# Attention of a fused two-layer kernel: block-diagonal keys, row maxima written on the chip, second scores 11 steps behind the first

## The chip, the cores and the metric

The kernel runs on one core of a Trainium2 chip, as one program with one launch. The metric is the device time of that program in microseconds (us). The kernel before takes 644.16 us (median of three runs, 643.35 to 644.80). One execution was profiled; its own time was 644.96 us, of which 643.2 us are the span from the first to the last instruction of the trace.

The engines are named as in the profile: PE is TensorE's matrix products and PEld its weight loads, DVE is VectorE, ACT is ScalarE, POOL is GpSimd, and SP is SyncE, which issues most of the DMAs (SPq in the rows).

## The reference

Two layers work on an activation `x` of 8 batches x 256 tokens x 128 features in float32. Layer 0 has an attention and a mixture of 32 experts; layer 1 has a linear attention and a slot-based mixture. Only layer 0's attention is touched. After normalisation and modulation of the input, it is

```
Q = einsum('bsd,hdk->hbsk', q, W_query)      # 16 heads of 8 features
K = einsum('bsd,hdk->hbsk', q, W_key)
V = einsum('bsd,hdv->hbsv', q, W_val)
attn  = softmax(einsum('hbqk,hbnk->hbqn', Q, K) / sqrt(8), axis=-1)
heads = einsum('hbqn,hbnv->hbqv', attn, V)
out   = einsum('hbqv,hve->bqe', heads, W_out)
```

so for each batch there are 16 heads, each with a 256 x 256 table of scores.

## The kernel before

The program has five stages one after the other, with a barrier of all engines between them: `prepare` (modulation, weights, first normalisation), `attention`, `experts`, `linear_attention`, `slots`. The change lies in `attention` and in what `prepare` does for it.

*Stacks.* To keep float32 accuracy on products that round their operands, Q and K are split in a rounded part and a remainder (`qk_hi` by ACT, L628; `qk_lo` by DVE, L482). Each head gets a stack of rows in which products of the parts line up: three parts of 8 rows, and two further rows for the row maximum, padded to 32. The parts come from other partitions, so they go through DRAM: SP writes six pieces to `stacks` (`write_stacks`, L396 and L399) and reads them back (`read_stacks`, L408 and L410). Before, queries are block-diagonal: `qblk` holds four heads' queries in four blocks of 32 rows with zeros elsewhere, and `ks` holds the four heads' keys below one another. The reads come in two halves of eight heads.

*Two rounds of scores.* A batch has 16 steps `k`; a step is one group of four heads, one block of 128 rows and two of the four heads. In the first round PE forms scores with queries on the partitions (`scores`, L735) into a ring of two PSUM banks, and DVE takes row maxima (L583). DVE negates and splits the maxima (`negate`, L506 and L508), PE transposes them (L749), ACT copies them to `mt` (L633), and SP carries them with four small DMAs for each half into the two extra rows of `qblk` (L418), against rows of ones in `ks`. In the second round (`shifted`, L759) PE forms the scores transposed, with the maximum already subtracted, and ACT takes the exponential (L640). `products` (L770) multiplies these by the values in eight chunks a batch, each of four products that use 32 columns of the array side by side; a column of ones among the values gives the sum. `us` (L647) copies the result, `heads` (L783) transposes it back, DVE divides (L495, L497), then come a transpose (L789), the output weights (L796) and the residual (L513).

*Order.* All engines run the same windows, one for each batch and two more to drain: window `b` does the first round of batch `b`, the second round and products of `b-1` (by the list `SHIFTS`), and output of `b-2`. Inside a window each engine's order is written out by `if ... k == n`. The ring makes first scores of step `k` wait for the maxima of step `k-2`; exponentials hold second scores back in the same way. Projection of the next batch (L722 to L724) is at step 3, and its split at steps 5 (ACT) and 6 (DVE). In windows 8 and 9, `late` prepares the experts' weights at the rate of one part a step: PE transposes (L814), ACT rounds (L652), DVE takes the remainder (L519).

On DVE in window 0, applying the normalisation of batch 2 (L66, step 5) waits for POOL's `rstd`, which POOL computes behind a product of output weights and gates (L378); that product waits for a DMA.

Of the kernel before, what the change touches and what calls it, by code (L numbers as in the profile page):

```python
# [17 lines left out]
HB = 4  # L18
HG = H // HB
STACK = P // HB  # L20
M_ROW = 3 * DK
# [18 lines left out]
def row_constants():  # L40

    return np.ascontiguousarray((np.arange(P) % DK < 2).astype(np.float32)[:, None])
# [30 lines left out]
def network(nc, A, out):  # L73
    with ExitStack() as ctx:
# [20 lines left out]
        T["rows"] = sb("rows", [P, 1])  # L95
# [30 lines left out]
        stacks = nc.dram_tensor("stacks", (2, H, STACK, S), F32, kind="Internal").ap()  # L126
# [4 lines left out]
        prepare(nc, T, A, loads, sems)  # L131
        attention(nc, T, A, loads, gate_rows, stacks, sems)
# [11 lines left out]
def prepare(nc, T, A, loads, sems):  # L144


    with ExitStack() as own:
        def tmp(name, shape, dt=F32):
# [7 lines left out]
        wk = tmp("wk", [P, H, DK])  # L156
        sgn = tmp("sgn", [P, 4, B])
# [6 lines left out]
                       "whi", "wlo", "g_ps", "g_rows", "pad"] +  # L164
                 ["f_" + n for n in NORM_SEMS], own)

        with nc.Block() as block:
# [17 lines left out]
            def _(pool):  # L185
# [10 lines left out]
                for w in (T["down_hi"], T["down_lo"]):  # L196
                    nc.gpsimd.memset(w[:, EP, :].bitcast(F32), 0.0).then_inc(s["pad"], 1)
                norm_pool_rstd(nc, pool, s, "f", TB, T, T["norm"], 1)

            @block.scalar  # L200
            def _(act):
                act.dma_start(wq[:, :, :], A["L0_attn_W_query"].rearrange("h d k -> d h k")).then_inc(s["wqkv"], 16)
                act.dma_start(wk[:, :, :], A["L0_attn_W_key"].rearrange("h d k -> d h k")).then_inc(s["wqkv"], 16)
                act.dma_start(T["wv"][:, :, :], A["L0_attn_W_val"].rearrange("h d k -> d h k")).then_inc(s["wqkv"], 16)
                act.dma_start(T["rows"][:, :], A["rows"]).then_inc(s["wqkv"], 16)
                act.wait_ge(s["small"], 64)
                nc.scalar.activation(cs[:, :, :], c[:, :, :], ACT.Silu).then_inc(s["cs"], 1)
                act.wait_ge(s["wqkv"], 4 * 16)
                for j, w in enumerate((wq, wk)):
                    nc.scalar.activation(T["wqk_hi"][:, j, :], w[:, :, :].rearrange("p h k -> p (h k)"), ACT.Copy).then_inc(s["whi"], 1)  # L210

            @block.vector
            def _(dve):

                dve.wait_ge(s["const"], 5)
                nc.vector.tensor_copy(T["ones_r"][:, :], T["ones"][:, :]).then_inc(s["const"], 1)
                dve.wait_ge(s["ct_ps"], 1)
                nc.vector.tensor_copy(ct[:, :, :], ps[0][:, 0:2 * B]).then_inc(s["ct"], 1)
                dve.wait_ge(s["whi"], 2)
                for j, w in enumerate((wq, wk)):  # L220
                    nc.vector.tensor_tensor(T["wqk_lo"][:, j, :], w[:, :, :].rearrange("p h k -> p (h k)"),
                                            T["wqk_hi"][:, j, :].bitcast(F32), ALU.subtract).then_inc(s["wlo"], 1)
# [47 lines left out]
def attention(nc, T, A, loads, gate_rows, stacks, sems):  # L270
# [3 lines left out]
    with ExitStack() as own:  # L274
        def tmp(name, shape, dt=F32):
# [8 lines left out]
        ks = [tmp(f"ks{i}", [P, HG, S], F32R) for i in range(2)]  # L284
        qblk = [tmp(f"qblk{i}", [P, HG, HB, S], F32R) for i in range(2)]
        vaug = [tmp(f"vaug{i}", [P, TB, H, STACK]) for i in range(2)]
        mx = tmp("mx", [P, TB, HG, HB])
        nm = tmp("nm", [P, TB, HG, HB, 2])
        mt = [tmp(f"mt{i}", [2 * HB, 2, S]) for i in range(2)]
        pt = tmp("pt", [P, 2, TB, HB, S])  # L290
        us = tmp("us", [P, HG, S])
# [12 lines left out]
        rows = [pt[:, 0, 0, k, :] for k in range(2)]  # L304
# [13 lines left out]
                 ["ht_ps", "ht", "ht_hi", "ht_lo", "v_ps", "v", "qk_ps", "qk_hi", "qk_lo", "row_q", "row_k", "row_out", "stack_out", "stack0", "stack1", "max",  # L318
                  "s_ps", "nm_hi", "nm", "mt_ps", "mt", "mblk0", "mblk1", "st_ps", "pt", "pv", "us", "ut_ps", "rec", "o",
                  "ot_ps", "ots", "xo", "x1", "zero0", "zero1", "vinit", "vone"], own)  # L320
# [1512 lines left out]
```

## Time and profile before

| | |
|---|---|
| median of three runs | 644.16 us |
| profiled execution, its time / its span | 644.96 / 643.2 us |
| busy in the span | PE 530.8, DVE 389.0, ACT 295.3, POOL 146.4 us |
| `prepare` and the read of batch 0 | 0 to 37.6 us |
| attention windows 0 to 7 | 37.6 to 191.0 us |
| windows 8 and 9, with the experts' weights | 191.0 to 221.5 us |
| experts, linear attention, slots | 221.5 to 643.2 us |

A window is counted here from PE's first score product of a batch to that of the next. A busy share alone does not tell what a stage is bound by: the ends of matrix products are modelled in the profile, and products overlap, so it is of more use to see when the next one starts. Bracketed text in a row of the timeline is idle time of that engine before it, and what ended it. The column PEclk is the share of TensorE's full clock that was granted.

### The profile page before, as it was taken

How to read it: one execution, taken by the hardware profiler on the slowest of the kernel's cores; microseconds unless marked ns; L12 is line 12 of the kernel's file. 1: busy time of each engine (PE TensorE's matmuls, PEld its weight loads, DVE VectorE, ACT ScalarE, POOL GpSimd, SP SyncE). 2: the span in 40 equal slices, each digit the busy share in tenths (PEclk: the TensorE clock that was granted, in tenths of full speed). 3: DMA queues.
4: the chain of work that ended last, by engine and by line, in shares of the span. 5: the costliest groups of instructions: out<-in, count | busy, mean ns of one | idle time of the engine just before them, and what ended most of it. 6: DMA issues, size and time to landing. Idle time of an engine off the chain costs nothing. (4 is left out here: it accounts for less than half of the span.)

```text
span 643.2 us, 9659 instructions
## 1 busy us (share of the span) xinstructions
PE 530.8 (83%) x3162; PEld 407.1 (63%) x3162; DVE 389.0 (60%) x1062; ACT 295.3 (46%) x509; POOL 146.4 (23%) x169
## 2 busy tenths in 40 slices
PE   2335999999997579979999999778836899999985
PEld 1234565566654367867768788546725788888874
DVE  0535777777767566767786966545643455555541
ACT  1101766666667345635646454332302345554552
POOL 1402101110001007436564466422120011110000
PEclk9995999999999879979999999858956799999999
DMA  9452433234304000000000000000000000000002
GB/s 219 107 158 86 112 100 102 77 109 118 102 17 133 7 11 1 1 1 0 2 0 1 1 1 2 1 0 1 1 1 0 0 2 2 0 0 1 2 4 62
DMA packets 37565, 24.78 MB, mean 39 GB/s; under 512 B 13626, under 2 KB 36244, under 8 KB 37524
## 3 DMA queue, kind: packets, MB, share of 16 engines
q1 hardware_dynamic: 30754, 24.08, 13.5%
q10 hardware_dynamic: 6770, 0.20, 0.6%
q8 instruction: 21, 0.34, 0.2%
q14 instruction: 20, 0.16, 0.1%
HBM read 16.38 MB, written 7.62 MB: 37 GB/s over the span
## 5 line engine op out<-in xcount | busy, mean ns | idle before, releaser
L583 DVE TENSOR_REDUCE a_mx<-a_ring 128x2 f32<-128x512 f32 x128 | 85.6, 688 | 37.7 <-PE a_ring L735 37.6
L951 POOL TENSOR_TENSOR e_aw_lo<-e_aw,e_aw_hi 128x512 fp32r<-128x512 f32 x68 | 88.4, 1306 | 68.7 <-ACT e_aw_hi L1102 68.5
L640 ACT ACTIVATE a_pt<-a_st 128x512 f32<-128x512 f32 x128 | 72.4, 594 | 36.6 <-PE a_st L759 35.6
L735 PE MATMUL a_ring<-a_ks,a_qblk 128*128 128x256 f32 x256 | 64.5, 340 | 22.3 <-DMA a_ks<-stacks 11.5
L735 PEld LDWEIGHTS a_ring<-a_ks,a_qblk 128*128 128x128 f32 x256 | 43.0, 206 | 44.6 <-issue 16.6
L1029 DVE TENSOR_TENSOR e_su<-e_sg,e_u 128x512 f32<-128x512 f32 x68 | 46.6, 685 | 39.9 <-PE e_u L1160 25.3
L1097 ACT ACTIVATE e_sg<-e_g 128x512 f32<-128x512 f32 x68 | 40.4, 594 | 54.9 <-PE e_g L1160 54.9
L1102 ACT ACTIVATE e_aw_hi<-e_aw 128x512 fp32r<-128x512 f32 x68 | 42.4, 627 | 26.0 <-DVE e_aw L1038 24.3
L759 PE MATMUL a_st<-a_qblk,a_ks 128*128 128x512 f32 x128 | 48.7, 411 | 1.4 <-DMA a_qblk<-a_mt 1.4
L1038 DVE TENSOR_TENSOR e_aw<-e_su,e_w 128x512 f32<-128x512 f32 x64 | 44.0, 688 | 9.1 <-PE e_w L1169 3.1
L770 PE MATMUL a_u<-a_pt,a_vaug 128*32 128x256 f32 x512 | 40.9, 391 | 0.4 <-ACT a_pt L640 0.4
L1728 PE MATMUL s_mb<-w,s_hid 128*128 128x128 f32 x256 | 30.0, 275 | 0.7 <-ACT s_hid L1694 0.7
L1728 PEld LDWEIGHTS s_mb<-w,s_hid 128*128 128x128 f32 x256 | 29.2, 192 | 1.1 <-ACT s_hid L1694 1.1
L1178 PE MATMUL e_y<-e_aw_hi,down_hi 128*128 128x512 f32 x68 | 27.2, 400 | 3.2 <-POOL e_aw_lo L951 3.2
L1158 PE MATMUL e_u<-e_h_hi,gu_hi 128*128 128x512 f32 x68 | 28.3, 417 | 1.8 <-DVE e_su L1029 1.8
L66 DVE TENSOR_SCALAR h<-x,mv,rstd 128x128 f32<-128x128 f32 (+1 forms) x64 | 22.4, 420 | 11.5 <-POOL rstd L59 11.5
L1158 PE MATMUL e_g<-e_h_hi,gu_hi 128*128 128x512 f32 x68 | 29.4, 432 | 0.0
L57 POOL TENSOR_TENSOR veps<-mv,eps 128x2 f32<-128x2 f32 (+1 forms) x24 | 5.6, 235 | 103.2 <-DVE mv L51 103.1
L1160 PE MATMUL e_u<-e_h_hi,gu_lo 128*128 128x512 f32 x68 | 27.9, 410 | 0.0
L1160 PE MATMUL e_g<-e_h_hi,gu_lo 128*128 128x512 f32 x68 | 27.7, 408 | 0.0
L1159 PE MATMUL e_u<-e_h_lo,gu_hi 128*128 128x512 f32 x68 | 27.7, 408 | 0.0
L1159 PE MATMUL e_g<-e_h_lo,gu_hi 128*128 128x512 f32 x68 | 27.7, 407 | 0.0
(315 smaller groups left out, 1167.7 us busy)
## 6 DMA issues: line engine op xcount, KB each, us to landing
stacks<-a_qk_hi SPq DMA_DIRECT2D x32, 128.0 KB, 2.4
a_qblk<-stacks SPq DMA_DIRECT2D x64, 64.0 KB, 1.9
a_ks<-stacks SPq DMA_DIRECT2D x16, 256.0 KB, 2.8
stacks<-a_qk_lo SPq DMA_DIRECT2D x16, 128.0 KB, 2.4
a_qblk<-a_mt SPq DMA_DIRECT2D x64, 4.0 KB
out_dram<-x SPq DMA_DIRECT2D x1, 896.0 KB, 4.6
p_wmod<-in_L_wmod_dram SPq DMA_DIRECT2D x2, 384.0 KB
wln_b<-n_L_ffn_expert_gate_dram SPq DMA_DIRECT2D x1, 512.0 KB, 10.6
```

The costliest lines, as they stand in the source:

```text
L583: nc.vector.tensor_reduce(mx[:, qt, g, 2 * ip:2 * ip + 2], ring[k % 2][:, :, :], AX.X, ALU.max).then_inc(s["max"], 1)
L640: nc.scalar.activation(pt[:, g % 2, nt, 2 * ip:2 * ip + 2, :], st[k % 2][:, :, :], ACT.Exp, scale=ATTN_SCALE).then_inc(s["pt"], 1)
L735: last = nc.tensor.matmul(ring[k % 2][:, a, :], qblk[par][:, g, 2 * ip + a, qt * P:(qt + 1) * P], ks[par][:, g, :], start=True, stop=True)
L759: nc.tensor.matmul(st[k % 2][:, :, :].rearrange("p a n -> p (a n)"), ks[par][:, g, nt * P:(nt + 1) * P], qblk[par][:, g, 2 * ip:2 * ip + 2 ...
L951: nc.gpsimd.tensor_tensor(aw_lo[:, n % HL, :], aw[:, n % AW, :], aw_hi[:, n % HL, :].bitcast(F32), ALU.subtract).then_inc(s["aw_lo"], 1)
L1029: nc.vector.tensor_tensor(su[:, n % SU, :], sg[:, n % 2, :], u_ps[n % 2][:, :], ALU.mult).then_inc(s["su"], 1)
L1038: nc.vector.tensor_tensor(aw[:, n % AW, :], su[:, n % SU, :], w_ps[p % 2][:, :], ALU.mult).then_inc(s["aw"], 1)
L1102: nc.scalar.activation(aw_hi[:, n % HL, :], aw[:, n % AW, :], ACT.Copy).then_inc(s["aw_hi"], 1)
L1158: nc.tensor.matmul(d, T["gu_hi"][:, j, p, :], x_hi, start=True, stop=False)
L1159: nc.tensor.matmul(d, T["gu_hi"][:, j, p, :], x_lo, start=False, stop=False)
L1160: nc.tensor.matmul(d, T["gu_lo"][:, j, p, :], x_hi, start=False, stop=True).then_inc(s[done], 1)
L1728: last = nc.tensor.matmul(mb[:, k * P:(k + 1) * P], hid[:, j, k * P:(k + 1) * P], T["w2"][:, j, :], start=(j == 0), stop=(j == HC - 1))
```

## The change

Keys become block-diagonal instead of queries, in stacks of 24 rows a head, so four heads take 96 rows; rows 96 to 111 are for the maxima of all eight heads of a half, and a constant pattern of ones in `kblk` picks the right pair of rows. `scores` is now one product of 96 rows and 512 columns; `shifted` is two of 128 rows and 256 columns. PE's transpose puts the maxima at partitions 96 to 111 at once, and ACT writes them straight into the query stack `qs`; the small DMAs and `mt` are gone. `read_stacks` is one read of five DMAs. Zeros and ones of the big tiles, which live from `prepare` on, are set there. `products` works on a group of four heads at a time with eight products; two groups share one half of `u`, since the value weights of odd and even groups start 16 columns apart, so `us` is half as wide and `heads` has two transposes instead of four. Second scores run 11 steps behind the first: five in the same window, 11 in the next. Several steps move to other places.

```diff
-STACK = P // HB
-M_ROW = 3 * DK
+STACK = 3 * DK
+M_ROW = HB * STACK
+MAXES = 2 * 2 * HB
+QUAD = P // HB
...
+                nc.gpsimd.memset(T["nm"][:, :, :], 0.0).then_inc(s["zero"], 1)
+                for i in range(2):
+                    nc.gpsimd.memset(T["vaug"][i][:, :], 0.0).then_inc(s["vinit"], 1)
+                nc.gpsimd.memset(T["kblk"][0][0:M_ROW, :, :, :].bitcast(F32), 0.0).then_inc(s["zero"], 1)
...
                 norm_pool_rstd(nc, pool, s, "f", TB, T, T["norm"], 1)
+                nc.gpsimd.memset(T["kblk"][1][0:M_ROW, :, :, :].bitcast(F32), 0.0).then_inc(s["zero"], 1)
...
-        SHIFTS = [[], [0, 1], [], [2, 3]] + [[k] for k in range(4, 8)] + [[], [8, 9]] + [[k] for k in range(10, 16)]
+        LAG = HALF + 3
+
+        def value_weights(b, g, nt, i):
+
+            start = (nt * H + HB * g + i) * QUAD + (0 if g % 2 else QUAD // 2)
+            return vaug[b][:, start:start + QUAD]
...
-                nc.gpsimd.memset(qblk[1][:, :, :, :].bitcast(F32), 0.0).then_inc(s["zero1"], 1)
...
+                def read_stacks(b, par):
+
+                    sp.wait_ge(s["stack_out"], STACK_OUT * (b + 1))
+                    need(sp, s["st_ps"], 16 * (b - 1))
+                    rows = stacks[:, :, :].rearrange("(k g i c) d s -> k i (c d) g s", k=2, g=HG, i=HB)
                     for i in range(HB):
+                        sp.dma_start(kblk[par][i * STACK:(i + 1) * STACK, :, i, :].bitcast(F32), rows[1, i]).then_inc(s["stack"], 16)
+                    sp.dma_start(qs[par][0:M_ROW, :, :].bitcast(F32),
+                                 stacks[0:3 * H, :, :].rearrange("(g n) d s -> (n d) g s", g=HG)).then_inc(s["stack"], 16)
...
-                def maxima(b, half, par):
-
-                    sp.wait_ge(s["mt"], 2 * b + half + 1)
-                    for i in range(HB):
-                        r = i * STACK + M_ROW
-                        sp.dma_start(qblk[par][r:r + 2, 2 * half:2 * half + 2, i, :].bitcast(F32),
-                                     mt[half][2 * i:2 * i + 2, :, :]).then_inc(s[f"mblk{half}"], 16)
...
+                    nc.scalar.activation(qs[par][M_ROW:M_ROW + MAXES, 2 * half:2 * half + 2, :],
+                                         ma[M_ROW:M_ROW + MAXES, 0:S].unsqueeze(1).to_broadcast([MAXES, 2, S]), ACT.Copy).then_inc(s["mt"], 1)
...
-                    for a in range(2):
-                        last = nc.tensor.matmul(ring[k % 2][:, a, :], qblk[par][:, g, 2 * ip + a, qt * P:(qt + 1) * P],
-                                                ks[par][:, g, :], start=True, stop=True)
+                    nc.tensor.matmul(ring[k % 2][:, :, :].rearrange("p a n -> p (a n)"), qs[par][0:M_ROW, g, qt * P:(qt + 1) * P],
+                                     kblk[par][0:M_ROW, g, 2 * ip:2 * ip + 2, :].rearrange("p a n -> p (a n)"),
+                                     start=True, stop=True).then_inc(s["s_ps"], 1)
...
+                    for nt in range(TB):
+                        for i in range(HB):
+                            last = nc.tensor.matmul(u[i * QUAD:(i + 1) * QUAD, half, :], value_weights(par, g, nt, i),
+                                                    pt[:, g % 2, nt, i, :], start=(g % 2 == 0 and nt == 0),
+                                                    stop=(g % 2 == 1 and nt == TB - 1), skip_group_check=True)
...
+                        if back and k < LAG:
+                            shifted(b - 1, k + 16 - LAG, 1 - par)
+                        if front and k >= LAG:
+                            shifted(b, k - LAG, par)
+                        if back and k % 4 == 0:
+                            products(b - 1, k // 4, 1 - par)
```

On PE in a window, from the products of a batch on (`a_ring` are first scores, `a_st` second scores, `a_u` products with the values), before:

```order
L770 MATMUL a_u<-a_pt,a_vaug 32x256 x4
L733 REGISTER_ALU
L735 MATMUL a_ring<-a_ks,a_qblk 128x256 x2
L759 MATMUL a_st<-a_qblk,a_ks 128x512
L733 REGISTER_ALU
L735 MATMUL a_ring<-a_ks,a_qblk 128x256 x2
L759 MATMUL a_st<-a_qblk,a_ks 128x512
L770 MATMUL a_u<-a_pt,a_vaug 32x256 x4
```

and of the changed kernel, from the end of one window into the next (`a_ma<-ident,a_nm` is the transpose of the maxima):

```order
L739 MATMUL a_ring<-a_kblk,a_qs 128x512
L762 MATMUL a_st<-a_qs,a_kblk 128x256 x2
L774 MATMUL a_u<-a_pt,a_vaug 32x256 x8
L739 MATMUL a_ring<-a_kblk,a_qs 128x512
L762 MATMUL a_st<-a_qs,a_kblk 128x256 x2
L744 REGISTER_ALU
L748 REGISTER_ALU
L752 MATMUL a_ma<-ident,a_nm 128x128 x2
```

The value products stand in groups of eight instead of four, half as often, and first and second scores have exchanged their shapes.

On DVE in window 0, from the tile for batch 0 on (`h` is the normalised input of batch 2, `a_qk_lo` the remainder of batch 1), before:

```order
L611 MEMSET a_qblk 128x4096
L583 TENSOR_REDUCE a_mx<-a_ring 128x2 x2
L48 BN_STATS stats<-x 128x6 x2
L51 BN_AGGR mv<-stats 128x2 x2
L583 TENSOR_REDUCE a_mx<-a_ring 128x2 x2
L489 COPY a_vaug<-a_ma 128x32x8
L583 TENSOR_REDUCE a_mx<-a_ring 128x2 x2
L66 TENSOR_SCALAR h<-x,mv,rstd 128x128 x2
L583 TENSOR_REDUCE a_mx<-a_ring 128x2
L482 TENSOR_TENSOR a_qk_lo<-a_qk,a_qk_hi 128x512
```

and of the changed kernel in the same window:

```order
L587 TENSOR_REDUCE a_mx<-a_ring 128x2 x6
L490 TENSOR_TENSOR a_qk_lo<-a_qk,a_qk_hi 128x512
L587 TENSOR_REDUCE a_mx<-a_ring 128x2
L495 COPY a_vaug<-a_ma 128x32x8
L587 TENSOR_REDUCE a_mx<-a_ring 128x2
L512 TENSOR_SCALAR a_nm<-a_mx 128x2x8
L514 SCALAR_TENSOR_TENSOR a_nm<-a_mx,a_nm 128x2x8
L587 TENSOR_REDUCE a_mx<-a_ring 128x2
L55 BN_STATS stats<-x 128x6 x2
L58 BN_AGGR mv<-stats 128x2 x2
L587 TENSOR_REDUCE a_mx<-a_ring 128x2 x3
L73 TENSOR_SCALAR h<-x,mv,rstd 128x128 x2
```

The remainder of batch 1 now stands ahead of the normalisation of batch 2, which has moved from step 5 to step 11, and statistics from step 1 to step 8.

On SP, from the last load of a weight in window 0 on (`stacks` is the DRAM buffer), before:

```order
L466 DMA a_slot<-in_L_ffn_slot_embeds_dram 128x4x128
L396 DMA stacks<-a_qk_hi 16x8x256 x4
L399 DMA stacks<-a_qk_lo 16x8x256 x2
L408 DMA a_qblk<-stacks 32x2x256 x4
L410 DMA a_ks<-stacks 128x2x256
L418 DMA a_qblk<-a_mt 2x2x256 x4
L408 DMA a_qblk<-stacks 32x2x256 x4
L410 DMA a_ks<-stacks 128x2x256
L418 DMA a_qblk<-a_mt 2x2x256 x4
```

and of the changed kernel:

```order
L474 DMA a_slot<-in_L_ffn_slot_embeds_dram 128x4x128
L432 DMA stacks<-a_qk_hi 16x8x256 x4
L432 DMA stacks<-a_qk_lo 16x8x256 x2
L440 DMA a_kblk<-stacks 24x4x256 x4
L441 DMA a_qs<-stacks 96x4x256
```

A batch has 11 DMAs instead of 24; what was read in two halves comes in one, and the last of the five is of 96 x 4 rows of 1 KB where it was 128 x 2.

## Rows read from the trace of the kernel before

**Rows 1.** Busy time by window (us; stretch, length, engines, granted clock, DMA share, GB/s).
```profile
37.64:61.54 23.90, 12.49 (x48) 9.63 (x48) 12.27 (x26) 2.17 (x4) 3.91 (x4) 0.67 0.48 132
99.87:119.08 19.21, 17.87 (x147) 11.45 (x147) 14.54 (x33) 12.45 (x24) 1.62 (x3) 1.00 0.35 99
137.36:155.22 17.86, 17.69 (x150) 11.34 (x146) 14.47 (x34) 12.41 (x25) 1.62 (x3) 1.00 0.37 105
172.82:190.96 18.14, 17.30 (x146) 10.63 (x143) 13.61 (x30) 11.22 (x22) 0.00 (x0) 1.00 0.12 32
190.96:221.51 30.55, 22.74 (x175) 13.29 (x172) 19.89 (x54) 18.22 (x37) 2.21 (x3) 0.97 0.24 71
```

**Rows 2.** Timeline in window 0 (start us, us, engine, line, operation).
```profile
44.75 2.49 SPq L396 DMA_DIRECT2D stacks<-a_qk_hi  x4
48.87 2.34 POOL L378 TENSOR_TENSOR wo_b<-wo_b,wo 128x1024 f32<-128x1024 f32 x1 [15.53 <-DMA wo_b<-gate_rows]
52.24 0.60 DVE L66 TENSOR_SCALAR h<-x,mv,rstd 128x128 f32<-128x128 f32 x2 [8.24 <-POOL rstd L59]
53.36 0.68 DVE L482 TENSOR_TENSOR a_qk_lo<-a_qk,a_qk_hi 128x512 fp32r<-128x512 f32 x1
```

**Rows 3.** Timeline of SP's DMA issues in the window that starts at 137.36.
```profile
144.69 2.51 SPq L396 DMA_DIRECT2D stacks<-a_qk_hi  x4
147.25 1.26 SPq L399 DMA_DIRECT2D stacks<-a_qk_lo  x2
150.28 1.72 SPq L408 DMA_DIRECT2D a_qblk<-stacks  x4
152.04 0.43 SPq L410 DMA_DIRECT2D a_ks<-stacks  x1
```

**Rows 4.** DMA issues of the key reads (KB each, median us from issue to landing).
```profile
a_ks<-stacks SPq DMA_DIRECT2D x16, 256.0 KB, 2.8
```

**Rows 5.** Timeline of POOL and DVE ahead of window 0.
```profile
17.93 0.71 POOL L59 TENSOR_TENSOR rstd<-veps,neg_half 128x2 f32<-128x2 f32 x1
20.05 0.58 DVE L66 TENSOR_SCALAR h<-x,mv,rstd 128x128 f32<-128x128 f32 x2
24.92 3.51 POOL L369 MEMSET a_qblk<- 128x4096 f32 x1
29.38 3.47 DVE L611 MEMSET a_qblk<- 128x4096 f32 x1 [0.80 <-issue]
```

**Rows 6.** Timeline of PE around one chunk of value products and a transpose.
```profile
125.16 0.39 PE L759 MATMUL a_st<-a_qblk,a_ks 128*128 128x512 f32 x1
125.38 0.40 PE L735 MATMUL a_ring<-a_ks,a_qblk 128*128 128x256 f32 x2
125.62 0.39 PE L759 MATMUL a_st<-a_qblk,a_ks 128*128 128x512 f32 x1
125.94 0.64 PE L770 MATMUL a_u<-a_pt,a_vaug 128*32 128x256 f32 x8
126.51 0.30 PEld L735 LDWEIGHTS a_ring<-a_ks,a_qblk 128*128 128x128 f32 x2 [0.41 <-DVE a_mx L583]
126.87 0.57 PEld L783 LDWEIGHTS a_mb<-ident,a_us 128*128 128x128 f32 x4
127.41 0.30 PEld L735 LDWEIGHTS a_ring<-a_ks,a_qblk 128*128 128x128 f32 x2
```

**Rows 7.** The page's group of value products (count | busy us, mean ns | idle before).
```profile
L770 PE MATMUL a_u<-a_pt,a_vaug 128*32 128x256 f32 x512 | 40.9, 391 | 0.4 <-ACT a_pt L640 0.4
```

**Rows 8.** Timeline of PE in `late`, products of 64, 128 and 32 rows in turn.
```profile
210.54 0.22 PE L819 MATMUL a_ring<-ident,a_shu 64*128 64x64 f32 x1
210.70 0.30 PE L820 MATMUL a_ring<-ident,a_shd 128*64 128x128 f32 x1
210.93 0.24 PE L821 MATMUL a_ring<-ident,a_gw 32*128 32x32 f32 x1
```

More of the change, by code:

```diff
@@ L1 @@
+import itertools
 from contextlib import ExitStack
@@ L40, in row_constants @@
 def row_constants():
-    return np.ascontiguousarray((np.arange(P) % DK < 2).astype(np.float32)[:, None])
+    rows = np.zeros((P, HG, HB), np.float32)
+    for g, i in itertools.product(range(HG), range(HB)):
+        r = M_ROW + (g % 2) * 2 * HB + 2 * i
+        rows[r:r + 2, g, i] = 1.0
+    return np.ascontiguousarray(rows)
 def norm_vector_stats(nc, dve, s, name, x_tiles, N, n):
@@ L676, in window @@
                             nc.scalar.activation(ots[:, :], mb[:, 0:S], ACT.Copy).then_inc(s["ots"], 1)
-                        if front and k == 11:
-                            maxima(b, 0)
-                        if back and k == 10:
-                            products(b - 1, 0)
-                        for n in SHIFTS[k]:
-                            if back:
-                                exponentials(b - 1, n)
+                        if front and k == 10:
+                            maxima(b, 0, par)
+                        if back and k == 13:
+                            products(b - 1, 1)
+                        if nxt2 and k == 14:
+                            modulated(b + 2, par)
+                        if back and k < LAG:
+                            exponentials(b - 1, k + 16 - LAG)
+                        if front and k >= LAG:
+                            exponentials(b, k - LAG)
                         if isinstance(b, int) and b >= B:
@@ L746, in maxima @@
                         pe.wait_ge(s["mt"], 2 * b + 1)
-                    for g in range(2):
-                        for t in range(TB):
-                            last = nc.tensor.transpose(ma[0:2 * HB, g * S + t * P:g * S + (t + 1) * P],
-                                                       nm[:, t, 2 * half + g, :, :].rearrange("p i l -> p (i l)"), T["ident"][:, :])
+                    for t in range(TB):
+                        last = nc.tensor.transpose(ma[:, t * P:(t + 1) * P], nm[:, t, :], T["ident"][:, :])
                     last.then_inc(s["mt_ps"], 1)
@@ L781, in heads @@
                         pe.wait_ge(s["o"], TB * b + t)
-                    for g in range(HG):
-                        last = nc.tensor.transpose(mb[:, g * P:(g + 1) * P], us[:, g, t * P:(t + 1) * P], T["ident"][:, :])
+                    for half in range(2):
+                        last = nc.tensor.transpose(mb[:, half * P:(half + 1) * P], us[:, half, t * P:(t + 1) * P], T["ident"][:, :])
                     last.then_inc(s["ut_ps"], 1)
@@ L858, in window @@
                             pe.wait_ge(later["wo_b"], 1)
-                        if tail and k == 13:
+                        if tail and k == 10:
                             project_out(b - 2)
+                        if nxt2 and k == 13:
+                            transposed(b + 2)
+                        if back and k == 15:
+                            heads(b - 1, 0)
                         if isinstance(b, int) and b >= B:
```

249 lines of the change are left out of this document (110 added, 139 removed).

## The prediction

> **What bounds the kernel now.** I read the busy time by window first, since everything the change touches lies in windows 0 to 9. In windows 1 to 6 the first scores of two batches stand 17.6 to 19.2 us apart; PE is busy for nearly all of it (17.69 of 17.86 us) where DVE has 14.47 and ACT 12.41 [rows 1]. PE sets these windows, with one reservation: a window of 19.21 us holds as much work (147 products' records against 150, PE 17.87 us), and the difference of 1.35 us is idle time at its start, waiting for the key stack. So a chain of DMAs stands close behind PE.
>
> Window 0 is another case: 23.90 us with PE and DVE busy for half of it, at a granted share of 0.67, so mostly at the lower of the clock's two levels. The timeline shows one hole: DVE waits 8.24 us for POOL's `rstd`, which stands behind `wo_b`, which waits for a DMA; and the remainder of batch 1 comes behind that on DVE, at 53.36, though its other half was written from 44.75 on [rows 2].
>
> Then I read SP's issues of a window: 7.33 us after the window's start (137.36) the first writes go out, the second pair ends at 148.51, reads begin at 150.28, the keys are issued at 152.04 [rows 3] and land 2.8 us later [rows 4], at 154.8, just ahead of the next window at 155.22.
>
> **The change part by part.** All sums are against the profiled execution's 644.96 us, 0.80 above the median of the runs.
>
> *Ahead of window 0.* POOL now also clears the second key tile inside `prepare`, behind `rstd`, which ends at 18.64. A clear of 4096 elements takes 3.51, so POOL ends at 22.15 where DVE ended the stage at 20.63 [rows 5]: up to +1.5, less if `rstd` comes earlier, since ACT no longer waits for the one-column `rows` at the end of its DMA queue. The other clears come ahead of POOL's wait for DVE, where POOL idles. Against that, DVE's clear (29.38 to 32.85), for which the reads of batch 0 waited, goes, and the patterned copy in its place holds up nothing before the first maximum. And the read is whole instead of half: +1.0, by the estimate below. Sum between -1.0 and +2.5; I take +0.4, so the first score is at 38.0.
>
> *Window 0.* The remainder of batch 1 comes at step 5, ahead of the wait, and the normalisation of batch 2 at step 11, some 10 us after the window's start, at about 49 to 50. POOL's product ended at 51.21 [rows 2]; SP has five issues fewer ahead of its loads (2.2 us), so it ends near 49 and `rstd` near 50. The stall shrinks from 8.24 to 0 or 1. Without it the window's work takes 23.90 - 8.24 = 15.7, so PE is ready for batch 1 at 53.7. Its stack: writes from about 43.2 (44.75 less the saved issues), six at 0.62 to 47, landing at 49.5, five reads at 0.43, the last landing some 3.4 after its issue: 54.6, with 56 as the bad end. The later of the two is 54.6, where it was 61.54: **-6.9**, less the 0.4 counted ahead, which is inside it. Bounds -8.0 (PE alone) and -4.
>
> *Products in eights.* A chunk starts 0.32 after the product before it, where 512 columns take 0.22 (125.16 to 125.38), and the next weight load starts 0.57 after the chunk: 0.67 in all [rows 6]. The chunk's eight records take 0.64 from first start to last end at 0.391 each [rows 6, 7], so its second set of four starts 0.25 after the first; the two sets are worth 0.50, the change into four column tiles and back 0.17. A group of eight has four sets and one change: 1.17, against 1.34. Four groups a batch save 0.7. If nothing of the change's cost goes, 0; if the idle time shown behind a chunk, 0.41, went whole with four of eight changes, 1.6.
>
> That changes of tile cost something is also what the Trainium skill states (TensorEngine Tiling, Key Properties): changing the tiling mode, not just the tile, "drains the TensorE". The start times of this trace agree with it, at 0.17 for a change into the mode and back. By 1.6 instead of 0.7 PE's window would be 0.9 shorter, and the DMA chain below would keep most of that.
>
> *First and second scores* exchange shapes. Two products of 256 columns take 0.24 (125.38 to 125.62), one of 512 takes 0.22 [rows 6]; 16 of each a window before and after: 0. No row has a product of 96 rows; the nearest, of 64 and 32, are a rival below.
>
> *Transposes.* Four take 0.54 (126.87 to 127.41) [rows 6], 0.11 to 0.13 each; maxima lose four a batch, `heads` four: 8 x 0.11 = 0.9.
>
> PE's window is then 17.7 - 0.7 - 0.9 = 16.1, and with some 0.4 of waits, since the longer group leaves DVE with nothing for a step and then two steps at once, 16.5. DVE keeps its 14.5; ACT loses half of the two `us` copies.
>
> *The DMA chain.* Eight small DMAs a batch leave SP's queue, so no read waits behind them, and reads no longer stand on both sides of the wait for the maxima. But the read that the next window waits for now has 768 KB instead of 512 KB. ACT's rounding stands one step earlier and ahead of that step's exponential: it can follow the projection directly, at 5.3 after the window's start instead of 7.33 (between 4.6 and 7.3). From there 5.6 to the reads (144.69 to 150.28), 1.8 to the last issue (150.28 to 152.04) [rows 3], and 384 KB instead of 256 to land: between 2.8 and 4.2 (in proportion) [rows 4], 3.5 taken, with 0.3 of queueing. 16.5, as long as PE's window. When the chain is late as in the window of 19.21, by 1.35, the window is 17.8. I take 16.9 for windows 1 to 6. They began at 61.54 and ended at 172.82, 111.3 us; 6 x 16.9 = 101.4: **-9.9**. Bounds 16.2 (-14) and 18.2 (-2).
>
> *Window 7* has no projection, transpose or reads for later batches; 18.14 [rows 1] less 1.6 on PE, 16.5: **-1.7** (0 to -3).
>
> *Windows 8 and 9*, 30.55 with PE 22.74, DVE 19.89 and ACT 18.22 busy [rows 1]: no engine fills it, the chain of PE, ACT and DVE by two ring banks does, with exponentials between. Of 16 exponentials and second scores five go to window 7 (each 0.6 of ACT on that chain: 3.0 at most), the last batch's first transposes move ahead of the last remainder (1.2 to 1.5), and a product group shares its change. DVE's 19.9 stays, so I take **-3.5** (between -1 and -6).
>
> *Maxima.* Four DMAs between ACT's copy and the second scores become ACT's write of 16 partitions, no longer than the copy before. The lag gives them two steps (PE at 9, ACT at 10, use at 11), which PE's 1.0 a step covers if negation at step 7 comes in time.
>
> Sum: -6.9 - 9.9 - 1.7 - 3.5 = -22.0; 644.96 - 22.0 = 623.0 for a profiled execution, 622.2 at the median. The stages behind attention (421.7 us) are as before.
>
> **The rivals.**
> *The read of the stack sets the window.* For it: windows at 19.2 with PE idle, and a larger read. Against: four windows at 17.9 or less, an earlier start, a shorter queue. If the late chain is the rule, 16.5 + 1.35 with a start 0.3 later, 18.2: windows 1 to 6 give 2 instead of 10, so 630.
> *More comes than counted.* PE at 16.2 with the chain in front (-14), the drain windows without their five exponentials (-6): -29, or 615 (613 to 616).
> *The change does not do what it says.* The maxima are not ready 11 steps on: negation at step 7 waits behind `values` and the remainder, PE meets second scores too early and waits 1 us at steps 11 and 3 of each of eight windows, beyond what the chain hides: +10, so 632.
> *96 rows beside 128.* First scores use 96 rows, second scores 128, so PE would change its row grouping 32 times a window. In `late`, a product of 64 rows and 64 columns is followed after 0.16 by one of 128 rows, and that one, of 128 columns, after 0.23 by one of 32 rows; a 128-column transpose alone takes 0.11 to 0.13, so a change costs about 0.10 to 0.12 [rows 6, 8]. At 0.12, 32 changes are 3.8 a window: PE 16.1 + 0.4 + 3.8 = 20.3, so windows 1 to 6 take 122 (+10.5), window 7 +2, window 0 about 1 more: -22 + 26 = +4, or 648. It decides from 0.10 a change on; below that the kernel is faster, but by less. Against it: a product that leaves 32 rows unused can run as one of 128.
> The Trainium skill's list of configurations (TensorEngine Tiling, Available Configurations) has row tiles of 128, 64 and 32 and none of 96; that speaks for 96 running as 128, and no run here shows it yet.
>
> **How the numbers follow.** Forecast 0.62 (own range 616 to 629), stack read 0.17, more than counted 0.08, late maxima 0.04, row changes 0.09 (half of it and more slower: 0.05; the rest faster 0.02, no change 0.02). A difference of over 0.2%, 1.3 us, is about what a measurement here can tell from none. So faster 0.93, same 0.02, slower 0.05. The range from 612 to 633 takes in the stack read, late maxima and most of the better case.
>
> **What would show it.** Right: no wait of DVE for `rstd` above 1 us in window 0; first scores of batch 1 near 54.6; starts of first scores 16 to 18 apart after that, PE idle at a window's start only when the query stack lands late; a value group of about 1.17 from weight load to weight load plus its late start; the last residual near 199. Wrong: gaps between a first and a second score on PE (row changes), reads beginning more than 12 us after the window's start (chain), or PE waiting for ACT's copy of the maxima at steps 11 and 3. The forecast fails if the period stays above 18.2 or the hole in window 0 comes back elsewhere.

## The result and the profile after

The changed kernel takes 635.52 us (median of four runs, 632.85 to 636.39) beside 643.75 for the kernel before on the same chip: a ratio of 0.9859, with a 95% interval of 0.9819 to 0.9899. Measured a second time on another chip (`again`, the same code) it came to 637.42 beside 643.13, 0.9913 [0.9883, 0.9942]. It is faster by 0.9 to 1.4%. The forecast was 622.2, in a range of 612 to 633: the sign was right, and some two thirds of the gain did not come.

The profiled execution took 636.39 us, its span 634.6. First the busy time by window, cut as in [rows 1] (stretch, length, engines, granted clock, DMA share, GB/s); the last row is windows 1 to 6 together (in `again` 109.87):

```profile
39.79:56.30 16.51, 13.80 (x40) 9.38 (x40) 13.39 (x28) 6.07 (x10) 3.98 (x4) 1.00 0.59 175
93.32:112.99 19.67, 17.81 (x138) 13.36 (x139) 14.81 (x33) 12.76 (x24) 1.62 (x3) 0.91 0.30 82
130.95:148.32 17.37, 16.52 (x138) 11.95 (x138) 14.32 (x32) 12.32 (x24) 1.35 (x3) 1.00 0.33 91
166.13:183.29 17.16, 16.92 (x148) 11.65 (x148) 13.38 (x28) 11.91 (x22) 0.00 (x0) 1.00 0.11 32
183.29:213.95 30.66, 17.99 (x148) 12.61 (x144) 19.38 (x53) 14.31 (x30) 2.22 (x3) 0.90 0.18 52
56.30:166.13 109.83, 99.90 (x819) 71.95 (x819) 86.30 (x188) 75.58 (x142) 8.09 (x15) 0.98 0.32 87
```

| | forecast | measured |
|---|---|---|
| first score of batch 0 | 38.0 | 39.79 |
| first score of batch 1 | 54.6 | 56.30 |
| windows 1 to 6 (before 111.3) | 101.4 | 109.83 |
| window 7 | 16.5 | 17.16 |
| windows 8 and 9 (before 30.55) | 27.05 | 30.66 |
| stages behind (before 421.7) | 421.7 | 420.7 |

The granted clock of 1.00 in the row of window 0 does not fit its products: second scores last 0.63 us there up to 53.2 and 0.40 from 54.35 on, which speaks for the lower of the clock's two levels (1.2 and 2.4 GHz) in most of window 0. In the window from 93.32, at 0.91, the second and third step took 1.19 and 1.28 us where the windows beside it have 0.71 and 0.70; it is 1.1 longer by that alone.

Then what TensorE waited for in windows 2 to 6 (us in total, times, longest):

```profile
PE a_ring L739 <- DMA a_qs<-stacks: 6.7, 5, 2.0
PE a_st L762 <- ACT a_qs L634: 0.8, 4, 0.2
```

PE's busy time did shrink, from 17.69 us in a window [rows 1] to 16.52 where 16.1 was forecast, and it waits at every window's start, for the read of the stack and nearly nothing else. Why the read is late is seen where SP's issues and PE's products of window 5 (from 130.95) are put side by side. The SP queue's rows answer [rows 3]:

```profile
136.66 2.47 SPq L432 DMA_DIRECT2D stacks<-a_qk_hi  x4
139.17 1.25 SPq L432 DMA_DIRECT2D stacks<-a_qk_lo  x2
142.92 1.55 SPq L440 DMA_DIRECT2D a_kblk<-stacks  x4
144.52 0.36 SPq L441 DMA_DIRECT2D a_qs<-stacks  x1
```

and these are PE's rows of steps 9 and 10 and of the next window's first score:

```profile
141.41 0.50 PE L739 MATMUL a_ring<-a_kblk,a_qs 96*128 96x512 f32 x1
141.75 0.40 PE L762 MATMUL a_st<-a_qs,a_kblk 128*128 128x256 f32 x2
142.13 0.48 PE L739 MATMUL a_ring<-a_kblk,a_qs 96*128 96x512 f32 x1
142.45 0.40 PE L762 MATMUL a_st<-a_qs,a_kblk 128*128 128x256 f32 x2
...
148.32 0.50 PE L739 MATMUL a_ring<-a_kblk,a_qs 96*128 96x512 f32 x1 [0.56 <-DMA a_qs<-stacks]
```

The last write goes out at 139.8 and, with this window's median of 2.4 us from issue to landing, is there at 142.2. The reads go out at 142.92. In between ends, at 142.45 + 0.40 = 142.85, the second score of step 10, which is the last one of the batch before: its key tile is the one that the reads fill (`need(sp, s["st_ps"], 16 * (b - 1))`). The lag of 11 steps keeps that tile until step 10, and a read that is whole needs all of it. In five of the six reads of batches 2 to 7 the issue follows such a score by 0.07 to 0.08 us, and in five of six again in `again`. The landing of the writes stands close behind: without the hold these five reads could have started 0.3 to 0.8 us earlier, 3.4 us in all.

### The profile page after: what moved, and what is told of

It reads as the page before. It is cut to its first block and busy times, and to the rows that moved or that the text cites. A ratio compares the mean times of both kernels' runs of the same rounds, so it can differ in the third digit from the quotient of the medians.

```text
span 634.6 us, 9376 instructions
## 1 busy us (share of the span) xinstructions
PE 519.4 (82%) x3098; PEld 409.7 (65%) x3098; DVE 400.2 (63%) x1065; ACT 298.4 (47%) x513; POOL 150.5 (24%) x171
## 5 line engine op out<-in xcount | busy, mean ns | idle before, releaser
L642 ACT ACTIVATE a_pt<-a_st 128x512 f32<-128x512 f32 x128 | 74.8, 596 | 39.4 <-PE a_st L762 38.4
L739 PE MATMUL a_ring<-a_kblk,a_qs 96*128 96x512 f32 x128 | 64.5, 510 | 21.4 <-DMA a_qs<-stacks 18.5
L762 PE MATMUL a_st<-a_qs,a_kblk 128*128 128x256 f32 x256 | 55.8, 300 | 1.2 <-ACT a_qs L634 1.2
L762 PEld LDWEIGHTS a_st<-a_qs,a_kblk 128*128 128x128 f32 x256 | 47.7, 196 | 10.3 <-ACT a_qs L634 3.4
L739 PEld LDWEIGHTS a_ring<-a_kblk,a_qs 96*128 96x128 f32 x128 | 25.9, 204 | 40.2 <-DVE a_mx L587 16.9
L774 PE MATMUL a_u<-a_pt,a_vaug 128*32 128x256 f32 x512 | 34.3, 385 | 0.0
```

The costliest lines, as they stand in the source:

```text
L642: nc.scalar.activation(pt[:, g % 2, nt, 2 * ip:2 * ip + 2, :], st[k % 2][:, :, :], ACT.Exp, scale=ATTN_SCALE).then_inc(s["pt"], 1)
L739: nc.tensor.matmul(ring[k % 2][:, :, :].rearrange("p a n -> p (a n)"), qs[par][0:M_ROW, g, qt * P:(qt + 1) * P], kblk[par][0:M_ROW, g, 2 * ...
L762: last = nc.tensor.matmul(st[k % 2][:, a, :], kblk[par][:, g, 2 * ip + a, nt * P:(nt + 1) * P], qs[par][:, g, :], start=True, stop=True)
```

## The experiments

Times are medians beside the kernel before on the same chip. Lengths of windows are differences between first scores on PE.

### One step more of lag: `lag12`

```diff
-        LAG = HALF + 3
+        LAG = HALF + 4
```

> Only the lag between first and second scores is changed, from 11 steps to 12. Theory H (the hold): a batch's read may start only when the last second score has left the key tile that it fills, which is 11 steps into the window; in the trace of the changed kernel five of six reads start 0.07 us after that score ends and 0.3 to 0.8 us after the last write has landed. Then every read starts one step (1.05 us) later, windows 1 to 6 grow by 1.0 each: +6, about 641.5. Theory L (the landing): the read waits for the writes to the stack, whatever the lag: 0 to +1, 635.5 to 636.5. Theory P (TensorE's work is the period): 0.

646.75 us, 1.0101 [1.0043, 1.0158]: slower than the kernel before, and by these ratios 12 to 16 us above the changed kernel where H expected 6. Windows 1 to 6 took 117.43, 7.6 more. In the window from 133.54 to 153.21, of 19.67 us, the writes are out at 144.1 and the reads still wait for the score that ends at 147.6:

```profile
140.38 2.46 SPq L432 DMA_DIRECT2D stacks<-a_qk_hi  x4
142.88 1.24 SPq L432 DMA_DIRECT2D stacks<-a_qk_lo  x2
147.66 1.55 SPq L440 DMA_DIRECT2D a_kblk<-stacks  x4
```

So the hold ends last, as H says: all six reads start 0.08 behind such a score, five of them 1.2 to 1.8 after the last write has landed. L and P, which expected next to nothing, fall. H's size, 1.0 a window, is not shown. In windows 1 and 2, at full clock, the reads start only 0.5 later, since step 3, which no longer waits for ACT's copy of the maxima, takes 1.27 instead of 1.76; the windows are 0.2 longer. In windows 3 to 6, at 0.91 to 0.92 of the clock, the first steps cost some 1.5 more each, 6.0 together, where the changed kernel has one such window, of 1.1 (see the last section).

### The split one step earlier: `split_early`

```diff
-                        if nxt and k == 3:
+                        if nxt and k == 2:
                             project(b + 1)
```
(`high` from step 4 to 3, `low` from 5 to 4 likewise)

> Only the projection, its rounding and its remainder are moved one step earlier (steps 2, 3 and 4 for 3, 4 and 5), so the six writes go out and land some 1.05 us earlier in every window. Theory H (reads start when the last second score leaves the key tile): nothing in windows 1 to 6 except 0.3 us in the one window where the landing was last; batch 1 in window 0, where no buffer is held, gains up to 1: 634.5 to 635.5. Theory L (the read waits for the writes to land): 1.05 in each of windows 1 to 6, 629. Theory P: 0.

631.88 us, 0.9833 [0.9791, 0.9876]. Windows 1 to 6 took 103.84, 6.0 less, which is what L expected; but not for its reason. In the window from 108.50 the last write goes out at 116.5 and the reads at 119.80, again just behind a last second score (119.33 + 0.40):

```profile
113.35 2.48 SPq L432 DMA_DIRECT2D stacks<-a_qk_hi  x4
115.87 1.26 SPq L432 DMA_DIRECT2D stacks<-a_qk_lo  x2
119.80 1.55 SPq L440 DMA_DIRECT2D a_kblk<-stacks  x4
```

The hold ends 11.3 us into the window instead of 12.0, since the steps ahead of it are shorter: steps 2 and 3 together take 1.98 instead of 2.4, step 7 takes 0.56 instead of 0.84. Steps 2 and 3 come ahead of the remainder, so it is not its place that shortens them. In the changed kernel a second score of step 3 waits for ACT's copy of the maxima, and the projection (L725) stands behind it:

```profile
134.66 0.50 PE L762 MATMUL a_st<-a_qs,a_kblk 128*128 128x256 f32 x2 [0.16 <-ACT a_qs L634]
135.00 0.28 PE L725 MATMUL a_qk<-a_ht_hi,wqk_hi 128*128 128x256 f32 x1
```

In `split_early` the projection fills the time of that copy:

```profile
111.57 0.59 ACT L634 ACTIVATE a_qs<-a_ma 16x512 fp32r<-16x512 f32 x1
111.58 0.37 PE L725 MATMUL a_qk<-a_ht_hi,wqk_hi 128*128 128x256 f32 x1
```

Step 7 stands behind VectorE's remainder, so its part may be the remainder's; the edit moved both together, and no run tells them apart. I had not seen that these places set the pace of the steps, so both expectations were wrong in part. Another 1.1 of the 6.0 is the changed kernel's one window at 0.91 of the clock; none of the six here is below full clock.

### The read in halves: `halves_held` and `halves`

```diff
+                    g = slice(2 * half, 2 * half + 2)
-                    need(sp, s["st_ps"], 16 * (b - 1))
+                    need(sp, s["st_ps"], 16 * (b - 2) + HALF * (half + 1))   # halves; halves_held keeps the line
```
(five DMAs for each half, the first score of steps 0 and 8 waits for its half)

> The read of a batch's stacks is cut in two halves of five DMAs (groups 0 and 1, groups 2 and 3), and the first eight first scores wait for the first half alone; both halves still wait for the last second score on the key tile, so the start of the read is as it was. Theory S (the size of the read: 768 KB land 5.4 to 6.8 us after the read starts): half as much lands 1 to 2 us earlier, windows 1 to 6 and the start of window 0 and 1 shorter by 1 to 1.5 each: 625 to 628. Theory H alone (only the start of the read matters, issue and landing of the rest cost the same): 0 to -2. If the second half is late for step 8, it shows as a wait of TensorE there.

> As halves_held, but the first half waits only for the second score of step 7 of the batch two before (3 steps into the window), the second half for that of step 15. Theory H with the writes close behind: reads of the first half now start when the writes have landed, 0.3 to 0.8 us earlier than in halves_held: 2 to 4 less than halves_held over six windows. Theory L: as much or less. Theory P (TensorE's 16.1 us a window is reached already in halves_held): no difference from it.

`halves_held`: 633.10, 0.9859 [0.9827, 0.9891], windows 1 to 6 104.85. `halves`: 632.47, 0.9826 [0.979, 0.9862], 104.43. Both take 5 us out of these windows: a first half that PE waits for lands 2.7 to 2.8 us after its last issue (once 3.9), a whole read 3.8 to 5.2. Taking the hold away on top gives 0.4 us, not the 2 to 4 that H expected, since with the half read PE waits for a stack only twice in windows 2 to 6 of `halves_held`, 1.1 us in all. The hold alone, with the read whole, was taken away in no run. In windows 2 to 6 of `halves` PE waits for no stack; in windows 3 to 6 these are all its waits:

```profile
PE a_st L768 <- ACT a_pt L647: 1.1, 4, 0.3
PE a_st L768 <- ACT a_qs L639: 0.7, 4, 0.2
PE a_ring L745 <- DVE a_mx L592: 0.2, 1, 0.2
```

Windows 2 to 6 take 17.07 to 17.31. So 17.2 is the changed kernel's own pace, and the hold and the landing made 18.3 of it. Little of the 5 us reaches the total: the two profiled spans differ by 2.5. Windows 8 and 9 took 32.21, at a lower clock (see the last section), and the stages behind 1.0 more. And the half read brings the first score 1.6 earlier, but not batch 1's (56.56 beside 56.30): window 0 takes 18.33 instead of 16.51. Five more issues stand in SP's queue, the writes go out 7.0 us into the window instead of 5.0, and the wait of [rows 2] is back:

```profile
52.83 0.60 DVE L73 TENSOR_SCALAR h<-x,mv,rstd 128x128 f32<-128x128 f32 x2 [2.43 <-POOL rstd L66]
```

### Both: `halves_split`

> The halved reads with their own releases, and the projection, rounding and remainder one step earlier. In the halved kernel no first score waits for a stack in windows 2 to 6 and the period is 17.07 to 17.31; with the early split alone the steps without the wait for the stack sum to about 16.4. Theory O (without the wait for the stack the period is the lockstep of TensorE and VectorE, which the place of the remainder shortens by 0.5 to 0.8): windows 2 to 6 at 16.3 to 16.7, windows 1 to 6 at 99 to 101, 4 us less than halves or split_early. Theory L (the landing of the writes and of the first half sets the period): the chain starts a step earlier, 1.05 less a window, which gives much the same period but with TensorE waiting for the stack at each window's start. Rival: 17.2 is a floor that neither move lowers: 0 against halves.

628.22 us, 0.9758 [0.9687, 0.9829]; windows 2 to 6 at 16.27 to 16.65, 99.70 for windows 1 to 6. Theory O holds as to the size: with hold and landing out of the way the earlier projection, rounding and remainder are worth 0.7 a window, and the 16.5 of the forecast is reached. Steps 2 and 3 give 0.4 to 0.5 of it, step 7 0.3.

### Products in fours again: `fours`

```diff
-                        if back and k % 4 == 0:
-                            products(b - 1, k // 4, 1 - par)
+                        if back and k % 4 == 0:
+                            products(b - 1, k // 4, 1 - par, 1)
+                        if back and k in (2, 6, 10):
+                            products(b - 1, (k + 2) // 4, 1 - par, 0)
+                        if front and k == 14:
+                            products(b, 0, par, 0)
```
(on top of `halves_split`; the last argument is the block of four)

> Built on the halved reads with the early split, whose windows 2 to 6 take 16.3 to 16.65 us without any wait for a stack: here the value products of a group are issued in two fours two steps apart, as in the kernel before, and not as eight. Theory F (the forecast's term: a change into the four column tiles and back costs 0.17, and lies on the path): eight changes a batch for four, +0.7 in each of windows 2 to 6 and 7, 17.0 to 17.3. Rival U (what matters is lockstep with VectorE: a group of eight holds TensorE 1.0 us in one step while VectorE waits for scores, and spreading it lets VectorE's 0.69 us a step go on): -0.3 to -0.8, 15.7 to 16.2. Neither: within 0.15.

627.90 us, 0.9750 [0.9713, 0.9787]; windows 2 to 6 at 16.32 to 16.69. Neither theory: 16.53 a window beside 16.47, within 0.15 of the groups of eight. In the changed kernel a group of eight starts 0.32 behind the product before it, and the next weight load 1.00 behind the group:

```profile
135.94 0.40 PE L762 MATMUL a_st<-a_qs,a_kblk 128*128 128x256 f32 x2
136.26 1.07 PE L774 MATMUL a_u<-a_pt,a_vaug 128*32 128x256 f32 x16
137.26 0.19 PEld L739 LDWEIGHTS a_ring<-a_kblk,a_qs 96*128 96x128 f32 x1 [0.41 <-DVE a_mx L587]
```

Counted as in the prediction that is 1.1 where it had 1.17, so the saving of 0.7 a batch or a little more is there as work, and it does not shorten the window.

### The prologue: `clear_early` and `prologue`

```diff
+                nc.gpsimd.memset(T["kblk"][1][0:M_ROW, :, :, :].bitcast(F32), 0.0).then_inc(s["zero"], 1)
                 norm_pool_rstd(nc, pool, s, "f", TB, T, T["norm"], 1)
-                nc.gpsimd.memset(T["kblk"][1][0:M_ROW, :, :, :].bitcast(F32), 0.0).then_inc(s["zero"], 1)
```
(`prologue` also puts `p_ct` first on VectorE and the pattern of `kblk[0]` into the attention stage)

> Only POOL's clear of the second key tile is moved ahead of the normalisation's square root in the first stage, into the 8.2 us in which POOL waited for VectorE. Theory C (in the changed kernel the 3.51 us clear holds up two small VectorE operations, 2.00 and 1.91 us instead of 0.18, and with them the end of the stage): these take 0.18 again, first score 1.6 to 1.9 us earlier, at about 38.0 where it was 39.79, and all behind it as much earlier, so 1.7 us less than the changed kernel. Rival: the gates' operations wait for TensorE's projections, not for POOL, or window 0 gives the time back while it waits for a reciprocal root behind POOL's product: 0 to -0.3.

> The changed kernel with two edits in the first stage alone: POOL's clear of the second key tile ahead of its wait (as in clear_early), and VectorE's copy of the transposed conditions ahead of its three clears and rounding, the pattern of the first key tile written later beside that of the second. Theory C (the new clears on POOL hold up VectorE's copies: in the changed kernel the rounding of the ones takes 6.52 us where it took 0.85, so the copy for which TensorE's projections wait comes at 12.69 though its input is there at 8.7; and the second clear stops two operations for 2 us): projections start near 9, gates near 16.3, the attention stage near 18.7 in each run, first score at 33.5 to 35.5 where it was 39.8 and 40.1; 4 to 6 us less than the changed kernel. Rival: the weights' landing (13.5 to 14.2) or window 0 holds the gain back: at most 2.

`clear_early`: 633.80, 0.9856 [0.977, 0.9943], too wide to tell. Its first score came at 36.06, more than expected, but VectorE's first rounding happened to be short in that execution, so one profile does not prove the edit. The second run settles it. POOL and VectorE in the changed kernel:

```profile
1.56 6.52 DVE L254 CAST ones_r<-ones 128x128 fp32r<-128x128 f32 x1 [1.56 <-POOL ident L217]
12.69 0.17 DVE L261 COPY p_ct<-p_ps 128x16 f32<-128x16 f32 x1
17.15 3.51 POOL L232 MEMSET a_kblk<- 96x4096 f32 x1
18.69 2.00 DVE L277 TENSOR_SCALAR p_mag<-p_size 128x32 f32<-128x32 f32 x1
20.73 0.19 DVE L281 SCALAR_TENSOR_TENSOR gates<-p_sgn,p_mag 128x32 f32<-128x32 f32 x1
```

and VectorE in `prologue`:

```profile
8.71 0.18 DVE L255 COPY p_ct<-p_ps 128x16 f32<-128x16 f32 x1 [8.71 <-PE p_ps L289]
8.80 2.70 DVE L256 CAST ones_r<-ones 128x128 fp32r<-128x128 f32 x1
16.10 0.18 DVE L275 TENSOR_SCALAR p_mag<-p_size 128x32 f32<-128x32 f32 x1
16.31 0.19 DVE L279 SCALAR_TENSOR_TENSOR gates<-p_sgn,p_mag 128x32 f32<-128x32 f32 x1
```

The copy for which PE's projections wait comes 4.0 earlier, the gates 4.4, the first score at 35.23 instead of 39.79. Theory C holds by the profile. The time, 632.07 us, 0.9834 [0.9807, 0.9862], beside 0.9859 and 0.9913 for the changed kernel, is 2 to 5 us less, and only against the second of these clear of the intervals.

### The drain: `drain`

```diff
-                    if n == 2:
+                    if n == 0:
                         nc.vector.tensor_tensor(slot_sq[:, :, :], slot[:, :, :], slot[:, :, :], ALU.mult).then_inc(later["sq"], 1)
-                        if isinstance(b, int) and b == B and k in (3, 6):
+                        if isinstance(b, int) and b == B and k in (0, 6):
```

> Only VectorE's order in window 8 is changed: the squares and sums of the slots (step 2) and the statistics of the experts' normalisation (step 3) come at step 0, where VectorE waits 2.04 us for the first rounded weights. Theory D (windows 8 and 9 are set by the weights' chain of transposition on TensorE, rounding on ScalarE and remainder on VectorE, and 2.5 us of other VectorE work stands inside it between the second and the third remainder): the fourth transposition comes 1.5 to 2.5 us earlier and the two windows take 28.5 instead of 30.65, 2 us less than the changed kernel. Rival E (ScalarE's eleven exponentials set them): 0.

In the changed kernel 3 us of VectorE's other work stand between the second and the third remainder of the weights, and PE's fifth transposition waits for it:

```profile
187.08 0.69 DVE L525 TENSOR_TENSOR gu_lo<-a_ring,gu_hi 128x512 fp32r<-128x512 f32 x1 [1.04 <-ACT gu_hi L654]
187.69 0.68 DVE L528 TENSOR_TENSOR a_slot_sq<-a_slot 128x512 f32<-128x512 f32 x1
...
190.72 1.28 DVE L525 TENSOR_TENSOR gu_lo<-a_ring,gu_hi 128x512 fp32r<-128x512 f32 x2
```

With the two moved, windows 8 and 9 took 28.79 instead of 30.66, the fifth transposition starts 6.35 us after the first instead of 8.25, and no other work of PE or ACT was touched. Theory D holds by the profile. The time, 636.06, 0.9867 [0.9791, 0.9942], can't show 2 us: in the profiled execution the stages behind took 428.5 instead of 420.7, with the same code.

### Put together: `best`, `best2`, `best3`

> All four together: halved reads, early split, clear ahead of the root, VectorE's slots and statistics at step 0 of window 8; and POOL takes the root of batch 2 ahead of its product of the output weights, since in the halved kernel VectorE waits 2.43 us for that root in window 0. If the parts add (first score 1.7 earlier, window 0 at 16.0 to 16.5, windows 1 to 6 at 99 to 101, windows 8 and 9 at 28.5): 14 us less than the changed kernel, near 621. If the drain or the prologue give nothing, 624.

> As best, with the SP queue's ten loads of later weights and POOL's product of the output weights moved behind batch 1's stacks, which in best start only 7.04 us into window 0 and make it 18.40 long, with TensorE waiting for the stack 2 us and its granted clock low behind that. If batch 1's writes then start at some 4.4 us, as batch 2's do in the early split, and reads follow 9.7 us in, window 0 takes 15.5 to 16 and the first step of window 1 1.7 instead of 3.02: 3 to 4 us less than best, near 618.5. Rival: VectorE's wait for the root of batch 2, or the landing of the first reads, takes the place of the stack: 0 to -1.

> best2 with the same reordering of VectorE's first operations, and six of the loads of later weights behind batch 2's stacks, since in best2 those writes start 6.90 us into window 1, which takes 17.84. If window 1 comes to 16.5 (1.3 less) and the first score to 33.5 to 35.5 in every run: 2 to 4 us less than best2, 618.5 to 620.5 on the scale on which best2 has 622.4. Rival: no difference, because the early start is lost to a wait in window 0.

`best`: 622.23, 0.9679 [0.961, 0.9749]. VectorE no longer waits for the root there, and window 0 still takes 18.40, not the 16.0 to 16.5 expected: batch 1's writes start 7.0 us into it, and PE waits 1.57 for the stack. `best2`: 622.44, 0.9679 [0.9648, 0.971]: no less than `best`, where 618.5 was expected. Its windows from the first score to the last residual are 3.0 shorter (161.2 against 164.2, window 0 15.65 against 18.40), but the first score came at 37.49 against 33.51, by the same chance of VectorE's first rounding (6.37 us against 0.56). `best3` takes that chance away: 617.72 us, 0.9604 [0.958, 0.9629], the fastest here, 4% below the kernel before. Its windows 0, 1 to 6, 7, and 8 with 9 (for the clock of window 0 the same holds as above):

```profile
34.29:49.93 15.64, 14.10 (x40) 9.81 (x41) 12.10 (x26) 5.32 (x9) 1.00 (x3) 1.00 0.40 116
49.93:148.12 98.19, 96.42 (x820) 70.51 (x819) 85.64 (x188) 74.12 (x142) 11.10 (x17) 1.00 0.40 111
148.12:165.33 17.21, 16.97 (x151) 11.60 (x149) 14.18 (x32) 12.58 (x23) 0.00 (x0) 1.00 0.12 36
165.33:194.57 29.24, 18.83 (x148) 13.13 (x144) 19.44 (x52) 14.32 (x30) 2.19 (x3) 0.86 0.19 55
```

## Why the prediction was wrong

*The DMA chain, the step that failed.* "From there 5.6 to the reads": I took the reads to follow the writes, as in [rows 3], where the release of the buffer had long passed because each half had its own. In the changed kernel a whole read waits for the last of 16 second scores, 11 steps on. The terms beside it were too small as well. The writes went out at 5.6 to 5.8 (forecast 5.3), the reads at 12.0 (forecast 10.9), and the landing took 3.8 to 5.2 after the last issue (forecast 3.5 and 0.3). Added up over six windows, the chain is 10.8 longer than six times 16.5: 4.0 from the writes' start, half of it in the window at 0.91 of the clock, where they went out at 7.2; 3.4 from the hold; 4.0 from the landing of the read; 0.7 from that of the writes; and 1.2 less for the issues. The forecast's 16.9 had 2.4 of this in hand. So the hold, the term put at nothing, is a third, and the landing of the read, mis-sized, somewhat more. Windows 1 to 6 gave 1.5 us instead of 9.9, 8.4 of the 13.3 missed. `lag12` shows that the hold ends last; `halves` gives 5.4 back with hold and whole read gone; what is left of the 8.4 is pace and, in window 1, a start at half clock. The rival with "the read of the stack sets the window" named this outcome (18.2 a window; 18.3 measured) with a chance of 0.17: it had the late chain, but not the held buffer. The sign of being wrong that goes with it, reads more than 12 us after the window's start, came in four of six windows.

*TensorE's pace.* The sum of 16.1 of work and 0.4 of waits was the right size for what PE can do: 16.5 in `halves_split` and `fours`. For the order as it stands the pace is 17.2: the projection behind the copy of the maxima makes 0.4 of the difference, and step 7, perhaps by VectorE's remainder, 0.3. The term for groups of eight, 0.7, was right as work and worth nothing as time. Eight fewer transposes and the exchange of shapes at 0 held: at full clock a first score of 96 rows and the second score behind it start 0.23 to 0.35 apart, as such pairs did before (0.24 at 125.38 in [rows 6]), so the rival of 96 rows beside 128 falls. Late maxima were the smaller part of their rival: at step 3 the second score starts 0.6 to 0.7 behind the first, some 0.3 late for ACT's copy, where 1 us was feared; step 11 shows at most 0.1.

*Ahead of window 0*, +2.15 instead of +0.4. I priced POOL's second clear as an end of stage at 22.15. It ended at 20.66; what I left out is that clears on POOL stop VectorE. The second clear put the gates at 20.73 where the kernel before had 19.16, 1.6 of the 2.15. The first clears cost nothing against the kernel before, whose copy of the conditions came at 12.94 where it is at 12.69 here; they hid a gain, and `prologue`, which avoids both waits, has its first score 4.6 earlier. Chance has a part in the 2.15: in `drain`, with the same code up to there, VectorE was through before the second clear, and the first score came at 37.91.

*Window 0* was right: no wait for `rstd`, 16.51 long where 16.6 was forecast. The path was the forecast one, the stack of batch 1. `halves` shows how near it was: 2 us more in SP's queue bring back 2.43 of waiting. *Window 7* gave 1.0 of 1.7.

*Windows 8 and 9*, 0 instead of -3.5. I counted the five exponentials as lying on the chain of PE, ACT and DVE. They were not what it waits for: VectorE's other work was, in its old place, and `output` of step 3 joined it there; moving the two operations of `drain` gave 1.9. What else of the chain could shorten was not tried.

## What to carry to other kernels

When a change lets work run later, list what that work keeps busy, and for how long: a buffer's release can replace the landing of a transfer as the last thing that its next fill waits for. Then ask what stands next behind it: here the landing did, 0.3 to 0.8 us away, so that the release alone can have been worth no more than that. Merging two transfers into one merges their conditions too, and the latest of them counts. Work saved on an engine that runs in lockstep with another is time saved only if the other's turn comes earlier as well.

## What the runs showed of the hardware

*A row of POOL's clears can stop VectorE until the last of them ends.* The rounding of 128 x 128 ones took 0.85 us in the kernel before and 6.52 in the changed one, until POOL's clears ended at 8.0; in the executions of `clear_early`, `drain` and `best` it was through in 0.56 and the next rounding, 2.29 in the changed kernel, took 5.67 instead. Operations that read PSUM, and one with two inputs (`p_size`, 18.46), passed beside a clear at 0.18 to 0.19 us. That the two engines share a port which one holds for a whole instruction is what the Trainium skill states (SBUF — State Buffer, SBUF: two separate sides). The trace agrees, and shows a wait over several clears in a row.

*Behind a wait for the stack PE can run at half clock.* In `lag12` PE waited 1.90 us ahead of the window at 74.17 and 2.59 ahead of the one at 93.26. The first step of the one took 1.66 at a granted clock of 1.00, that of the other 3.01 at 0.50, the lower of the two levels (1.2 and 2.4 GHz):

```profile
74.17:75.83 1.66, 1.66 (x19) 0.91 (x19) 1.10 (x3) 0.60 (x1) 0.00 (x0) 1.00 0.05 10
93.26:96.27 3.01, 3.01 (x19) 1.42 (x19) 1.15 (x3) 0.60 (x1) 0.00 (x0) 0.50 0.00 0
```

The waits ahead of windows that lost clock in this way were 1.5 us (`again`, from 92.90) to 2.59; waits of 1.90 and 2.02 in `lag12` and of 2.00 in `prologue` cost none. The lower level was granted in windows 8 and 9 of some executions too, which then took 32.21 instead of 30.65 with the same code (in `halves`, 0.58 from 190.80 to 193.80). Why in some executions and not in others stays open. Also open is why reads in windows 2 and 3 land 1.0 to 1.4 us later than in windows 5 and 6.
